# Moving the first normalisation of an audio block from VectorE to ScalarE

## The chip, the core and the metric

The kernel runs on one core of a Trainium2 chip. Its time is the device time of one execution in microseconds (us). The core has five engines that each run their own list of instructions in order and wait for each other through semaphores: TensorE (PE: matrix products and transposes; PEld are its weight loads), VectorE (DVE), ScalarE (ACT), GpSimd (POOL) and SyncE (SP), which here only issues transfers.

## The reference, cut to what matters

x has 32 rows (sequences) of 256 frames with 128 features. A tokeniser (a product over windows of five frames) makes 252 tokens of 128 features for each row. Attention with 8 heads and a mixture of 8 experts follow, each behind a normalisation, with a residual around each:

```
def _layernorm(x, axis=-1, eps=1e-05):
    m = jnp.mean(x, axis=axis, keepdims=True)
    v = jnp.var(x, axis=axis, keepdims=True)
    return (x - m) / jnp.sqrt(v + eps)
...
    h = _L0_tok_ref(x, L0_tok_W, L0_tok_b)
    h = h + _L0_attn_ref(_layernorm(h, axis=-1), L0_attn_w_qkv, L0_attn_w_out, L0_attn_b_out, L0_attn_gamma, L0_attn_beta)
    h = h + _L0_ffn_ref(_layernorm(h, axis=-1), L0_ffn_Wr, L0_ffn_br, L0_ffn_W1, L0_ffn_b1, L0_ffn_W2, L0_ffn_b2)
    return h
```

`_L0_attn_ref` normalises its input once more (so h is normalised twice ahead of the projections) and adds its own input back. The kernel folds both normalisations into one scale per token: `z = (h - m) * rstd[2 + n]` goes to the queries, keys and values, and `base = h * (1 + rstd[n]) - m * rstd[n] + bias` is what the attention's result is added to. The change is about how z is made.

## The kernel before, in words

The 32 rows go through a software pipeline of steps. A step i works on several rows at once: it makes queries and keys of row i, the scores of row i-2 (for their maximum, `row_max`), the transposed scores of row i-4 (`scores_T`, `exp_scores`, `keep_causal`), the output projection and the second normalisation's factors of row i-5, the second normalisation itself (`normalise2`) and the expert choice of row i-6, and the scatter of row i-7 into expert bins. Steps 0 to 2 (`filling`) have an order of their own; from step 3 on each engine goes through eight slots hd = 0 to 7, one for each head, and the other work stands at fixed slots, written out by hand in each engine's `step`. So nothing but this order and the semaphores says what an engine does next. Steps 0 to 31 take a new row in, steps 32 to 38 drain; from step 33 on, and after the pipeline, the experts' tiles are computed.

What the change and the prediction touch, in a step i:

- POOL, slot 7 of step i-1: `norm_factor2` (L539 to L544, factors of the second normalisation), behind `keep_causal` (L505) of head 7. Then, in step i: `keep_causal` of head 0, and in slot 1 `norm_factors(i)` (L515 to L523): mean and variance of row i become rstd (signalled by `pool_rstd` at L520), then the residual's bias neg_mr (L522) and scale one_r (L523), signalled together by `pool_sc`.
- DVE, behind slot 3: `normalise(i, 0)` and `normalise(i, 1)` (L899) make z of the two halves of row i.
- ACT, slot 3: the exponentials of head 3 (L612), `normalise2` of row i-6 (L688), which writes into rec. In slot 6: zT_copy (L623) and `residual(i)` (L681), in slot 7 qk_copy (L633), and `exp_scores` of head 7.
- PE, slot 4: `z3_transpose` (L1344), which waits for `normalise2`, and behind it the second part of the tokeniser's product (`conv`, L1216), and in slot 5 the transposed scores (L1282, L1284) that the exponentials of head 5 wait for. In slot 6 `z_transpose(i)` (L1235) waits for z, and `project_qk` (L1244) follows it.

All engines are in order, so what stands behind a waiting instruction waits too. In the filling steps DVE makes z of the next row as soon as its factors are there; ACT copies the next row's transposed input (L618), from which PE computes that row's tokens.

Of the kernel before, what the change touches and what calls it, by code (L numbers as in the profile page):

```python
# [22 lines left out]
ALU = mybir.AluOpType  # L23
ACT = mybir.ActivationFunctionType
# [8 lines left out]
def build(nc, x, tok_w, tok_b, w_qkv, w_out, b_out, gamma, beta, w_r, b_r, w_1, b_1, w_2, b_2, out):  # L33
# [3 lines left out]
    HALF = T // 2  # L37
# [32 lines left out]
    with ExitStack() as ctx:  # L70
        def sb(name, shape, dt=F32):
            return ctx.enter_context(nc.sbuf_tensor(name, shape, dt))
# [48 lines left out]
        h = sb("h", [128, 2, 2, D])  # L121
# [3 lines left out]
        rstd = sb("rstd", [128, 2, 4])  # L125
        one_r = sb("one_r", [128, 2])
        neg_m = sb("neg_m", [128, 2])
        neg_mr = sb("neg_mr", [128, 2])
        base_h = sb("base_h", [128, 2, D])
        base = sb("base", [128, NB, 2, D])  # L130
        z = sb("z", [128, 2, 2, D])
# [177 lines left out]
        def filling(i):  # L309

            return isinstance(i.k, int) and i.n < 3
# [145 lines left out]
        def _(pool):  # L457
# [50 lines left out]
            def norm_factors(b):  # L508

                c = b.r % 2  # L510
                wait(pool, mv_sb, b)
                wait(pool, z_sb, b.lag(2), per=2)
                wait(pool, base_part, b.lag(1), per=2)
                wait_apart(pool)
                g.tensor_scalar(var_e[0:HALF, 0:2], mv[0:HALF, c, :, 1], 1.0, EPS, ALU.mult, ALU.add)  # L515
                g.tensor_scalar(neg_m[0:HALF], mv[0:HALF, c, :, 0], -1.0, 0.0, ALU.mult, ALU.add)
                g.tensor_scalar(var_e[0:HALF, 2:4], mv[0:HALF, c, :, 1], 1.0 + EPS, EPS * EPS, ALU.mult,
                                ALU.add).then_inc(pool_var, 1)
                wait(pool, pool_var, b)
                g.tensor_tensor(rstd[0:HALF, c, :], var_e[0:HALF], neg_half[0:HALF], ALU.pow).then_inc(pool_rstd, 1)  # L520
                wait(pool, pool_rstd, b)
                g.tensor_tensor(neg_mr[0:HALF], neg_m[0:HALF], rstd[0:HALF, c, 0:2], ALU.mult)  # L522
                g.tensor_scalar(one_r[0:HALF], rstd[0:HALF, c, 0:2], 1.0, 1.0, ALU.mult, ALU.add).then_inc(pool_sc, 1)  # L523

            def add_bias(b):
# [79 lines left out]
        def _(act):  # L605
# [9 lines left out]
            def xT_copy(b):  # L615
                wait(act, xT_ps, b)
                wait(act, conv_ps, b.lag(2))
                a.copy(xT[:, b.r % 2, :], ps[:, M0, 0:TIN]).then_inc(xT_sb, 1)  # L618
# [51 lines left out]
            def z3T_copy(b):  # L670
                wait(act, z3T_ps, b)
                wait(act, lg_ps, b.lag(2))
                a.copy(z3T[:, b.r % 2, :], ps[:, M0, 0:T]).then_inc(z3T_sb, 1)

            def residual(b):

                c = b.r % 2
                wait(act, pool_sc, b)
                wait(act, base_sb, b.lag(1))
                for n in range(2):  # L680
                    a.activation(base_h[0:HALF, n], h[0:HALF, c, n], ACT.Identity, bias=neg_mr[0:HALF, n:n + 1],  # L681
                                 scale=one_r[0:HALF, n:n + 1]).then_inc(base_part, 1)

            def normalise2(b):
# [44 lines left out]
            def step(i):  # L729
                s, b, u, r = i.lag(3), i.lag(4), i.lag(5), i.lag(6)  # L730
                if filling(i):
                    xT_copy(i.lag(-1))
                    if i.n > 0:
                        second_parts(i.lag(1))
                        v_copy(i.lag(1))
                    residual(i)
                    zT_copy(i)
                    qk_copy(i)
                    return first_parts(i)
                for hd in range(HEADS):  # L740
# [15 lines left out]
                    if hd == 0:  # L756
                        if i.lag(-1).live():
                            xT_copy(i.lag(-1))
                        if i.lag(1).live():
                            second_parts(i.lag(1))  # L760
                    if hd == 3 and r.live():
                        normalise2(r)
                    if hd == 6 and i.live():
                        zT_copy(i)
                        residual(i)
# [16 lines left out]
        def _(dve):  # L782
# [104 lines left out]
            def token_moments(b):  # L887
# [2 lines left out]
                wait_apart(dve)  # L890
                v.bn_aggr(mv[0:HALF, c, 0, :], stats[0:HALF, 0, :])
                v.bn_aggr(mv[0:HALF, c, 1, :], stats[0:HALF, 1, :]).then_inc(mv_sb, 1)

            def normalise(b, n):
                c = b.r % 2
                if n == 0:
                    wait(dve, pool_rstd, b)
                    wait(dve, zT_ps, b.lag(2))
                v.tensor_scalar(z[0:HALF, c, n], h[0:HALF, c, n], mv[0:HALF, c, n, 0:1],  # L899
                                rstd[0:HALF, c, 2 + n:3 + n], ALU.subtract, ALU.mult).then_inc(z_sb, 1)  # L900

            def prob_sums(b):

# [214 lines left out]
            def step(i):  # L1118
# [7 lines left out]
                def turn(*work):  # L1126
                    for stage, b, *rest_of in work:
                        if b.live():
                            stage(b, *rest_of)

                t = i.lag(-1)
                if filling(i):
                    if i.n == 0:
                        turn((normalise, i, 0), (normalise, i, 1))
                    turn((phase_differences, t), (third_parts, j), (tokens, t), (token_stats, t), (token_moments, t))
                    if i.n < 2:
                        turn((normalise, t, 0), (normalise, t, 1))
                    turn((first_rest, i))
                    for hd in range(HEADS):
                        turn((row_max, n, hd))  # L1140
                    return turn((second_max, n), (max_part1, n), (max_part2, n))
# [3 lines left out]
                tiles(1)  # L1145
                turn((row_max, n, 2), (positions, q), (own_position, q))
                tiles(2)
                turn((slot_sum, q), (row_max, n, 3), (slot_number, q), (normalise, i, 0), (normalise, i, 1))
                tiles(3)
                turn((prob_sums, u), (divide, u), (row_max, n, 4))  # L1150
                tiles(4)
# [389 lines left out]
```

## Time and profile before

| | |
|---|---|
| median of 3 runs | 540.33 us (538.69 to 543.21) |
| profiled execution, its own time | 541.9 us |
| its span, first to last instruction | 540.1 us |
| PE / PEld busy | 457.7 us (85%) / 386.1 us (71%) |
| DVE busy | 426.4 us (79%) |
| POOL busy | 404.7 us (75%) |
| ACT busy | 341.2 us (63%) |
| chain that ended last, largest shares | PE 61%, DVE 10%, issue 8%, DMA 6% |

Busy shares are averages over a filling part, a steady part (about 60 to 380 us, where the engines are fullest) and a tail of expert tiles. The views that the prediction reads are the timeline (instructions of an engine in order of time, with the idle time before them in brackets and what ended it), the chain that ended last, and tables of busy time and granted clock by stretches.

### The profile page before, as it was taken

What the parts mean: (1) busy time and instruction counts of PE and PEld (TensorE: products, weight loads), DVE (VectorE), ACT (ScalarE), POOL (GpSimd) and SP (SyncE); (2) the same over time, 40 slices, a digit from 0 to 9 for tenths busy, and PEclk for the clock granted to TensorE, in tenths of its full rate; (3) what the DMA queues carried; (4) which work ended last, traced back from release to release, by engine and by line L of the source; (5) the groups of instructions that cost most, each with busy time, mean ns of one, the idle gap of its engine ahead of it and who ended that gap; (6) DMA issues with size and microseconds to landing.
All of it is one profiled execution on the core that took longest, in us unless ns stands there. A gap on an engine that the chain in (4) does not pass through costs nothing.

```text
span 540.1 us, 17004 instructions
## 1 busy us (share of the span) xinstructions
PE 457.7 (85%) x4265; PEld 386.1 (71%) x4265; DVE 426.4 (79%) x1604; ACT 341.2 (63%) x910; POOL 404.7 (75%) x800
## 2 busy tenths in 40 slices
PE   4668899999999999999999999998789866667660
PEld 3456688888888888888888888887676655455540
DVE  6356888998999999999999999998866767477560
ACT  1242678777787887788877788877736632454430
POOL 5321467988888888998898999899746777577774
PEclk9997999999999999999999999999958965698885
DMA  3043555464554444544445544444505334755520
GB/s 88 0 126 97 159 160 160 128 168 128 146 147 129 126 126 144 145 143 129 135 121 145 150 135 125 135 123 116 150 26 145 84 91 134 195 154 149 150 73 13
DMA packets 63366, 67.50 MB, mean 125 GB/s; under 512 B 35139, under 2 KB 54351, under 8 KB 63314
## 3 DMA queue, kind: packets, MB, share of 16 engines
q1 hardware_dynamic: 56402, 53.92, 36.3%
q0 software_dynamic: 6336, 12.47, 6.9%
q10 hardware_dynamic: 576, 0.53, 0.3%
q8 instruction: 20, 0.33, 0.3%
q14 instruction: 32, 0.26, 0.2%
HBM read 40.46 MB, written 26.48 MB: 124 GB/s over the span
## 4 chain that ended last, share of the span: by engine, by line
PE 61%; DVE 10%; issue 8%; DMA 6%; SPq 5%; DVEq 4%; POOL 3%; ACT 3%; POOLq 0%; ACTq 0%
PE ps L1216 10%; PE ps L1244 5%; PE ps L1295 5%; PE ps L1282 5%; SPq L418 5%; DMA K<-splits 4%; PE ps L1268 4%; PE ps L1270 4%; PE ps L1399 4%; DVEq L332 3%; PE ps L1266 3%; PE ps L1410 3%; PE ps L1251 2%; PE ps L1284 2%; PE ps L1319 2%
## 5 line engine op out<-in xcount | busy, mean ns | idle before, releaser
L839 DVE TENSOR_REDUCE nmax<-ps 126x3 f32<-126x378 f32 x256 | 136.6, 545 | 17.8 <-PE ps L1270 15.3
L612 ACT ACTIVATE P<-ps 126x378 f32<-126x378 f32 x256 | 123.4, 483 | 39.5 <-PE ps L1284 38.8
L505 POOL TENSOR_SCALAR_AFFINE_SELECT P<-P 126x252 f32<-126x252 f32 x256 | 104.9, 420 | 37.3 <-ACT P L612 34.0
L571 POOL DMA_INDIRECT out_dram<-y,tile_in x70 | 70.2, 1002 | 26.0 <-issue 17.2
L563 POOL DMA_INDIRECT bins<-rec,slot x64 | 67.0, 1046 | 17.8 <-issue 12.5
L1282 PE MATMUL ps<-Q,K 99*126 99x252 bf16 x256 | 72.8, 285 | 0.0
L1270 PE MATMUL ps<-causal,ident_bf 126*126 126x252 bf16 x256 | 72.3, 282 | 0.0
L1268 PE MATMUL ps<-K,Q 96*126 96x252 bf16 x256 | 72.1, 282 | 0.0
L1266 PE MATMUL ps<-K,Q 96*126 96x126 bf16 x256 | 60.3, 235 | 11.8 <-DMA K<-splits 8.9
L1399 PE MATMUL ps<-tT,expert 128*128 128x128 f32 x140 | 38.2, 362 | 27.8 <-DVE expert L1058 23.4
L1284 PE MATMUL ps<-Q,K 99*126 99x126 bf16 x256 | 56.3, 220 | 0.0
L1399 PEld LDWEIGHTS ps<-tT,expert 128*128 128x128 f32 x140 | 26.3, 234 | 38.0 <-DVE expert L1058 32.4
L704 ACT ACTIVATE hidT<-ps,expert 128x128 f32<-128x128 f32 x70 | 25.7, 367 | 34.5 <-PE ps L1399 33.1
L1266 PEld LDWEIGHTS ps<-K,Q 96*126 96x126 bf16 x256 | 35.5, 139 | 16.4 <-DMA K<-splits 8.6
L1216 PE MATMUL ps<-tok_w_sb,xD 128*126 128x128 f32 x320 | 43.4, 285 | 1.5 <-DVE xD L799 1.5
L1058 DVE COPY expert<-experts 128x385 f32 x70 | 26.5, 381 | 22.4 <-issue 22.4
L1216 PEld LDWEIGHTS ps<-tok_w_sb,xD 128*126 128x126 f32 x320 | 40.5, 201 | 1.8 <-DVE o_bias L831 1.8
L1295 PE MATMUL ps<-P,V 126*32 126x252 f32 x512 | 41.7, 398 | 0.0
L681 ACT ACTIVATE base_h<-h,neg_mr,one_r 126x128 f32<-126x128 f32 x64 | 28.1, 486 | 18.5 <-POOL base L530 16.1
L1282 PEld LDWEIGHTS ps<-Q,K 99*126 99x126 bf16 x256 | 35.5, 139 | 5.2 <-issue 1.2
L1284 PEld LDWEIGHTS ps<-Q,K 99*126 99x126 bf16 x256 | 35.9, 140 | 2.1
L1268 PEld LDWEIGHTS ps<-K,Q 96*126 96x126 bf16 x256 | 36.6, 143 | 0.2
(176 smaller groups left out, 1318.4 us busy)
## 6 DMA issues: line engine op xcount, KB each, us to landing
splits<-parts SPq DMA_DIRECT2D x96, 126.0 KB, 2.4
Q<-splits SPq DMA_DIRECT2D x96, 126.0 KB
K<-splits SPq DMA_DIRECT2D x96, 126.0 KB
tile_in<-bins SPq DMA_DIRECT2D x70, 129.0 KB, 2.4
xt<-in_x_dram SPq DMA_DIRECT2D x32, 128.0 KB, 2.9
out_dram<-y,tile_in POOLq DMA_INDIRECT x70, 2.5
experts<-in_L_ffn_W_dram SPq DMA_DIRECT2D x2, 512.0 KB
bins<-rec,slot POOLq DMA_INDIRECT x64
```

The lines of the kernel that those rows point to most:

```text
L505: g.affine_select(out=diag, in_=diag, compare_op=ALU.is_ge, fill=0.0, base=0, pattern=[[0, 2], [1, HALF]], channel_multiplier=-1).then_inc ...
L571: g.indirect_dma_start(out.rearrange("b t u -> (b t) u"), bass.IndirectOffsetOnAxis(ap=tile_in[:, t % RING, IDCOL:REC].bitcast(I32), axis= ...
L612: a.activation(P[0:HALF, hd, :], ps[0:HALF, TRN + hd % 2, 0:TRI], ACT.Exp).then_inc(exp_sb, 1)
L839: v.tensor_reduce(nmax[0:HALF, b.r % 2, :, 0, hd], ps[0:HALF, NAT + hd % 2, 0:TRI].rearrange("p (c s) -> p c s", c=3), AX.X, ALU.max, nega ...
L1216: last = mm(ps[0:HALF, M1, at:at + D], source[:, first + k:first + k + HALF], w, start=(k == 0), stop=(k == len(weights) - 1), skip_group_ ...
L1266: mm(ps[0:HALF, bank, 0:HALF], Q[0:ROWS, c, hd, 0:HALF], K[0:ROWS, c, hd, 0:HALF], start=True, stop=False, skip_group_check=True)
L1268: mm(ps[0:HALF, bank, HALF:TRI], Q[0:ROWS, c, hd, HALF:T], K[0:ROWS, c, hd, :], start=False, stop=False, skip_group_check=True)
L1270: mm(bass_diag(ps[0:HALF, bank, 0:TRI]), ident_bf[0:HALF, 0:HALF], causal[0:HALF], start=False, stop=True, skip_group_check=True).then_inc ...
L1282: mm(ps[0:HALF, bank, 0:T], K[0:MROWS, c, hd, 0:HALF], Q[0:MROWS, c, hd, :], start=True, stop=True, skip_group_check=True)
L1284: mm(ps[0:HALF, bank, T:TRI], K[0:MROWS, c, hd, HALF:T], Q[0:MROWS, c, hd, HALF:T], start=False, stop=True, skip_group_check=True).then_in ...
L1295: mm(ps[32 * g:32 * g + 32, AV, s * T:(s + 1) * T], V[0:HALF, c, 0, 4 * s + g, :], P[0:HALF, 4 * s + g, 0:T], start=True, stop=False, skip ...
L1399: mm(ps[:, bank_hid(t), 0:128], expert[:, t % 4, 0:D], tT[:, t % 2, :], start=True, stop=True).then_inc(hid_ps, 1)
```

## The change

z is no longer made by DVE from the mean and rstd, but by ACT, as scale times h plus bias, in a new function `normalise` that stands at the start of each filling step and, from step 3 on, in slot 3 ahead of `normalise2`. The bias that it needs, minus mean times rstd of the double normalisation, is made by POOL in the same instruction as the residual's bias: neg_mr gets a second pair of columns. DVE's `normalise` goes, in the filling steps and behind slot 3.

```diff
-        neg_mr = sb("neg_mr", [128, 2])
+        neg_mr = sb("neg_mr", [128, 2, 2])
...
-                g.tensor_tensor(neg_mr[0:HALF], neg_m[0:HALF], rstd[0:HALF, c, 0:2], ALU.mult)
+                g.tensor_tensor(neg_mr[0:HALF], neg_m[0:HALF, None, :].to_broadcast([HALF, 2, 2]),
+                                rstd[0:HALF, c, :].rearrange("p (a n) -> p a n", a=2), ALU.mult)
...
+            def normalise(b):
+                c = b.r % 2
+                wait(act, pool_sc, b)
+                wait(act, zT_ps, b.lag(2))
+                for n in range(2):
+                    a.activation(z[0:HALF, c, n], h[0:HALF, c, n], ACT.Identity, bias=neg_mr[0:HALF, 1, n:n + 1],
+                                 scale=rstd[0:HALF, c, 2 + n:3 + n]).then_inc(z_sb, 1)
...
                 if filling(i):
+                    normalise(i)
                     xT_copy(i.lag(-1))
...
-                    if hd == 3 and r.live():
-                        normalise2(r)
+                    if hd == 3:
+                        if i.live():
+                            normalise(i)
+                        if r.live():
+                            normalise2(r)
...
-            def normalise(b, n):
-                c = b.r % 2
-                if n == 0:
-                    wait(dve, pool_rstd, b)
-                    wait(dve, zT_ps, b.lag(2))
-                v.tensor_scalar(z[0:HALF, c, n], h[0:HALF, c, n], mv[0:HALF, c, n, 0:1],
-                                rstd[0:HALF, c, 2 + n:3 + n], ALU.subtract, ALU.mult).then_inc(z_sb, 1)
...
-                    if i.n == 0:
-                        turn((normalise, i, 0), (normalise, i, 1))
...
-                    if i.n < 2:
-                        turn((normalise, t, 0), (normalise, t, 1))
...
-                turn((slot_sum, q), (row_max, n, 3), (slot_number, q), (normalise, i, 0), (normalise, i, 1))
+                turn((slot_sum, q), (row_max, n, 3), (slot_number, q))
```

The order on ACT, in a step of the steady part, from the copy of the values (slot 3) to the exponentials of head 5. Before (P is written by the exponentials, rec by `normalise2`):

```order
L649 COPY V<-ps 126x16x16
L612 ACTIVATE P<-ps 126x378
L688 ACTIVATE rec<-rec,neg_mz,rstd 126x128 x2
L612 ACTIVATE P<-ps 126x378
L673 COPY z3T<-ps 128x252
L612 ACTIVATE P<-ps 126x378
```

and with the change:

```order
L650 COPY V<-ps 126x16x16
L613 ACTIVATE P<-ps 126x378
L681 ACTIVATE z<-h,neg_mr,rstd 126x128 x2
L697 ACTIVATE rec<-rec,neg_mz,rstd 126x128 x2
L613 ACTIVATE P<-ps 126x378
L674 COPY z3T<-ps 128x252
L613 ACTIVATE P<-ps 126x378
```

The two instructions that make z now stand between the exponentials of head 3 and `normalise2`.

The order on ACT at the start, the filling steps 0 and 1. Before:

```order
L618 COPY xT<-ps 128x256 x2
L681 ACTIVATE base_h<-h,neg_mr,one_r 126x128 x2
L623 COPY zT<-ps 128x2x126
L633 ACTIVATE qk<-ps,qk_bias 128x252 x2
L640 CAST parts<-qk 128x504
L618 COPY xT<-ps 128x256
```

and with the change:

```order
L619 COPY xT<-ps 128x256
L681 ACTIVATE z<-h,neg_mr,rstd 126x128 x2
L619 COPY xT<-ps 128x256
L690 ACTIVATE base_h<-h,neg_mr,one_r 126x128 x2
L624 COPY zT<-ps 128x2x126
L634 ACTIVATE qk<-ps,qk_bias 128x252 x2
L641 CAST parts<-qk 128x504
L681 ACTIVATE z<-h,neg_mr,rstd 126x128 x2
L619 COPY xT<-ps 128x256
```

Each copy of the next row's input (xT) now stands behind z of this row.

## Rows read from the trace of the kernel before

**Rows 1.** Table of stretches: PE, PEld, DVE, ACT, POOL busy, clock, DMA share, GB/s.
```profile
200.00:300.00 100.00, 99.54 (x1055) 86.03 (x1054) 93.89 (x366) 78.86 (x209) 90.11 (x193) 1.00 0.47 137
```

**Rows 2.** Timeline of ACT, steady part: start, duration (us), instruction, [idle before].
```profile
226.37 0.49 ACT L612 ACTIVATE P<-ps 126x378 f32<-126x378 f32 x1 [0.82 <-PE ps L1284]
...
229.18 0.88 ACT L681 ACTIVATE base_h<-h,neg_mr,one_r 126x128 f32<-126x128 f32 x2 [0.72 <-POOL base L530]
229.96 0.81 ACT L633 ACTIVATE qk<-ps,qk_bias 128x252 f32<-128x252 f32 x2
230.67 0.48 ACT L612 ACTIVATE P<-ps 126x378 f32<-126x378 f32 x1
...
235.29 0.86 ACT L688 ACTIVATE rec<-rec,neg_mz,rstd 126x128 f32<-126x128 f32 x2
...
237.94 0.49 ACT L612 ACTIVATE P<-ps 126x378 f32<-126x378 f32 x1 [0.90 <-PE ps L1284]
```

**Rows 3.** Timeline of POOL, the same step.
```profile
231.32 0.40 POOL L505 TENSOR_SCALAR_AFFINE_SELECT P<-P 126x252 f32<-126x252 f32 x1
...
232.02 0.67 POOL L540 TENSOR_SCALAR var_e<-mv 126x2 f32<-126x2 f32 x1
...
233.56 0.63 POOL L544 TENSOR_TENSOR neg_mz<-neg_m,rstd 126x2 f32<-126x2 f32 x1
...
236.59 0.19 POOL L522 TENSOR_TENSOR neg_mr<-neg_m,rstd 126x2 f32<-126x2 f32 x1
236.75 0.19 POOL L523 TENSOR_SCALAR one_r<-rstd 126x2 f32<-126x2 f32 x1
```

**Rows 4.** Timeline of PE, the same step.
```profile
229.04 0.59 PE L1244 MATMUL ps<-zT,w_k 128*128 128x252 f32 x2
...
236.21 0.43 PE L1344 MATMUL ps<-ident,rec 126*128 126x126 f32 x2
```

**Rows 5.** The two instructions one_r of steps 6 and 31.
```profile
84.00 0.19 POOL L523 TENSOR_SCALAR one_r<-rstd 126x2 f32<-126x2 f32 x1
...
L523 POOL TENSOR_SCALAR one_r<-rstd x32: 191/191/281, 16.5 to 374.6; 126x2 f32<-126x2 f32 x32
```

**Rows 6.** Groups by line: z on DVE (total busy, mean ns, idle before).
```profile
L899 DVE TENSOR_SCALAR z<-h,mv,rstd 126x128 f32<-126x128 f32 x64 | 19.8, 352 | 7.6 <-POOL rstd L520 6.1
```

**Rows 7.** Timeline of DVE, the steady step.
```profile
231.96 0.68 DVE L872 TENSOR_TENSOR rest<-qk,parts 128x504 f32<-128x504 f32 x1
```

**Rows 8.** Filling: timeline of ACT (first row), then pieces of the chain of waits.
```profile
16.68 0.88 ACT L681 ACTIVATE base_h<-h,neg_mr,one_r 126x128 f32<-126x128 f32 x2 [2.28 <-POOL one_r L523]
...
14.91 1.57 PE ps L1216 x6
...
17.73 0.51 DVE z L899 x2
```

**Rows 9.** Timeline of PE: stretches of idle time and what ended them.
```profile
27.20 1.22 PE L1251 MATMUL ps<-w_v,zT 128*126 128x128 f32 x4 [1.48 <-ACT xT L618]
36.15 0.70 PE L1251 MATMUL ps<-w_v,zT 128*126 128x128 f32 x4 [1.62 <-ACT xT L618]
44.51 0.36 PE L1266 MATMUL ps<-K,Q 96*126 96x126 bf16 x1 [2.41 <-DVE nmax L839]
393.18 0.36 PE L1266 MATMUL ps<-K,Q 96*126 96x126 bf16 x1 [2.45 <-DMA K<-splits]
487.26 0.49 PE L1399 MATMUL ps<-tT,expert 128*128 128x128 f32 x2 [1.48 <-DVE expert L1058]
```

**Rows 10.** Table of stretches, PE alone: length, busy (instructions), granted clock, DMA.
```profile
44.00:46.00 2.00, 1.37 (x7) 0.61 0.78 233
392.00:400.00 8.00, 6.82 (x47) 0.54 0.03 10
488.00:490.00 2.00, 2.00 (x11) 0.54 0.51 130
490.00:492.00 2.00, 1.42 (x7) 0.61 0.73 213
```

More of the change, by code:

```diff
@@ L680, in residual @@
                 for n in range(2):
-                    a.activation(base_h[0:HALF, n], h[0:HALF, c, n], ACT.Identity, bias=neg_mr[0:HALF, n:n + 1],
+                    a.activation(base_h[0:HALF, n], h[0:HALF, c, n], ACT.Identity, bias=neg_mr[0:HALF, 0, n:n + 1],
                                  scale=one_r[0:HALF, n:n + 1]).then_inc(base_part, 1)
```

## The prediction

> **What bounds the kernel now.** I read first the table of stretches for 200 to 300 us: PE is busy 99.54 us of 100, DVE 93.89, POOL 90.11, ACT 78.86, at the full clock [rows 1]. So by busy time ACT has most room and DVE little, and moving z from DVE to ACT looks like relief. Busy time doesn't say who waits for whom, so I read the timelines of one steady step side by side. The rows to see:
>
> - ACT starts the exponentials of head 7 at 230.67, comes to `normalise2` (slot 3 of the next step) at 235.29 and to the exponentials of head 5 at 237.94, where it waited for PE [rows 2].
> - POOL starts `keep_causal` of head 7 at 231.32, right behind those exponentials (0.48 long), and works without a pause through both factor functions until one_r ends at 236.75 + 0.19 = 236.94 [rows 3].
> - PE transposes what `normalise2` made at 236.21, 0.06 after ACT ended it (235.29 + 0.86 = 236.15), with no idle time marked [rows 4].
>
> The period is (374.6 - 84.00) / 25 = 11.62 us, from one_r of step 6 to one_r of step 31 [rows 5].
>
> **The wait that the change adds.** z on ACT waits for `pool_sc`, that is for one_r. ACT gets there at 235.29, but one_r ends at 236.94: ACT stands still for 1.65 us. Then z takes 0.88 (the residual is the same form of instruction, two in 0.88 [rows 2]). Only then `normalise2` runs. DVE could wait for rstd without harm, since what stood behind it on DVE was not what PE wanted next; on ACT, `normalise2` stands behind the wait, PE waits for it in slot 4, and behind that transpose PE has the tokeniser's second part and the transposed scores of heads 5 to 7. ACT's exponentials wait for those, and POOL for the exponentials. The circle closes, since POOL's `keep_causal` of head 7 is ahead of its factor functions. One turn of it is one step, and its length, by the rows:
>
> - from the start of exponentials 7 to the end of one_r: 236.94 - 230.67 = 6.27 [rows 2, 3]
> - hand-over to ACT 0.06 (taken from ACT to PE above), z 0.88, `normalise2` 0.86, hand-over to PE 0.06: 1.86 [rows 2, 4]
> - from PE's transpose to exponentials 5: 237.94 - 236.21 = 1.73 [rows 2, 4]
> - from exponentials 5 to 7: 230.67 - 226.37 = 4.30 [rows 2]. In this stretch the residual waited 0.72 for POOL's bias sum, which will be early. The next copy (229.96) can't start before PE ended its product at 229.04 + 0.59 = 229.63 [rows 4], so I take 0.3 off: 4.0. The ends are 3.6 and 4.3.
>
> Sum 13.86, against 11.62: 2.24 more in each of 25 periods, 56.0 us.
>
> **The other parts.**
> - Behind the last affected one_r (step 31) the transpose comes 1.86 after it; now it comes 0.73 before it (236.21 against 236.94). So another 2.6 enters the drain.
> - Filling step 0: z waits for one_r, and the copy of the next input stands behind it. One_r releases ACT at 16.68 [rows 8]; z 0.88 and a copy of some 0.4 (half of the 0.81 for two [rows 2]) let PE start the next row's product at about 18.0, not 14.91. The 0.51 of z on DVE, which is in today's chain ahead of PE's second part, goes: 3.1 - 0.5 = 2.6.
> - Filling steps 1 and 2: ACT's copy xT ends PE's wait, in the first two of [rows 9], and z stands in front of it: 0.86 each, 1.7.
> - Steps 3 to 5 have no `normalise2` and steps 32 to 38 no z: nothing, except what shows in slots 4 to 7 (0 to 1 us; I take 0).
> - neg_mr with four columns in place of two: 0.19 for two [rows 3]; rstd's neighbours of such width cost no more by any visible row, so between 0 and another 0.19 in each step; I take 0. The upper end is 5 us, in the range.
> - DVE gives back z, 0.352 each [rows 6]. In the circle above DVE doesn't stand, so this gives nothing; its cover is PE and POOL, and it would count only if DVE set the pace (below).
>
> With the clock as it is: 541.9 (the profiled execution's own time) + 56.0 + 2.6 + 2.6 + 1.7 = 604.8. That execution is 1.6 above the median of 540.33, so 603 for the median.
>
> The rows price z at 0.88 on ACT against two of 0.352 on DVE, and the wait at more than either. The Trainium skill (ScalarE: Activation LUTs, Rules for kernel authors) speaks against the change as well: plain multiplies and additions belong on VectorE, not ScalarE. The trace agrees in direction (0.88 against 0.70 busy). By that rule alone the sum would be 0.18 for 32 steps, 6 us, 546; the wait, of which it is no part, makes the rest.
>
> **The clock.** While ACT is held, PE runs out of work. From exponentials 7 it is at its transpose after 236.21 - 230.67 = 5.54; the input will be there after 6.27 + 1.86 = 8.13. That is 2.6 us of idle PE in each step, or 2.3 if exponentials 7 come 0.3 nearer to PE's own work. What did the granted clock do behind such pauses? Behind 2.41 and 2.45 it was at its lower level, 1.2 GHz: 0.61 on average in 44 to 46, 0.54 in 392 to 400. Behind 1.48 and 1.62 early on it stayed up; behind 1.48 in the tail it fell [rows 9, 10]. So a pause of 2.3 to 2.6 lies where it fell twice out of twice, though the neighbourhood is denser here. How long it stays low: 0.54 and 0.61 over two stretches of 2 us is 3.4 us at half speed; 0.54 over 8 us is 7.4 us [rows 10]. PE's work behind the pause is in the circle, so 3.4 us at half speed leave 1.7 us of it undone. I take a fall in six of ten of the 26 steps: 26 x 0.6 x 1.7 = 26.5. The ends are no fall (0) and a fall in each with 7.4 us (26 x 3.7 = 96).
>
> Forecast: 603 + 26.5 = 630.
>
> **The rivals.**
> - *The clock holds.* The pause is just under 2.41, between dense work. Then 603, and with the ends of the terms 592 to 610. Chance 0.22.
> - *The clock stays low for longer.* A fall in each step of at least two such stretches: 603 + 26 x 3.4 = 691; cases from 660 up. Against it: a slower PE eats its own next pause, since POOL's part keeps its length. Chance 0.12.
> - *POOL's part gets shorter.* L540 and L544 took 0.67 and 0.63 where like instructions take 0.19, the first beside DVE's L872 (231.96 to 232.64) [rows 3, 7]. With one or both undisturbed the circle is 0.45 to 0.9 shorter, and the pause 1.4 to 1.8: 603 - 12 to 603 - 23, 580 to 591. Against it: DVE's L872 follows the same exponentials and `row_max` 7 in both kernels, so the meeting stays. The Trainium skill (SBUF — State Buffer, the single rule) has VectorE with two inputs from SBUF and GpSimd lock each other out; by it, too, the change could win this only by shifting L872. Chance 0.08.
> - *Only ACT's own time counts.* If POOL ran ahead by 1.65, z would cost 0.88 in 26 steps and the filling: 540.3 + 23 + 4.3 = 568. Against it: POOL can't be ahead of the exponentials that it follows. Chance 0.03.
> - *Faster: DVE sets the pace.* If PE's scores waited for `row_max` and this for z, DVE's 0.70 [rows 6] in 29 steps would come off: 540.3 - 20 = 520. It decides once DVE has no idle time and PE has some; DVE is at 94%, PE at 99.5% [rows 1], and it needs ACT's wait to cost nothing. Chance 0.03.
> - *No change*: gains and losses cancel, or the two orders come to the same. Chance 0.02.
>
> **How the numbers follow.** The forecast has 0.50 (612 to 660), the rivals 0.22, 0.12, 0.08, 0.03, 0.03 and 0.02. The range 584 to 668 leaves out about 0.2: most of the low-clock case, part of the short-POOL case and the last three. The runs before lie within 0.5% of their median, so 1% can be told from no change: faster 0.03, same 0.02, slower 0.95.
>
> **What would show it.** In the profile after: ACT idle ahead of z, released by one_r (L523 before), 1.3 to 1.7 us in each of 26 steps; PE idle 2.3 to 2.6 ahead of the transpose of rec; one_r to one_r 13.9 us where the clock is 1.00, longer where it isn't; POOL waiting for the exponentials of head 7; clock in 100 to 400 well under 1.00. The forecast is wrong if the clock is 1.00 there (first rival), if the period is under 13 us (POOL's part shorter), or if ACT's wait is there and PE has no pause: then something else covers it that I don't see.

## The result and the profile after

| | before | after |
|---|---|---|
| median of the runs timed together | 541.22 us (538.69 to 543.21) | 641.82 us (635.28 to 645.11) |
| profiled execution, own time / span | 541.9 / 540.1 us | 635.28 / 633.5 us |
| step 6's one_r to step 31's, per step | 11.62 us [rows 5] | 14.95 us |

The ratio is 1.179, with an interval of 1.172 to 1.187; the run of 645.11 counts as a slow one and isn't in it. The medians are 100.6 us apart. The prediction had 630, in a range of 584 to 668. The profiled execution is the fastest of the changed kernel's, so the traces differ by less than the medians: 93.4 us.

The page's first two parts, busy time (share of the span) and instructions by engine, and the granted clock in 40 slices:

```profile
PE 488.7 (77%) x4265; PEld 412.8 (65%) x4265; DVE 408.2 (64%) x1540; ACT 366.8 (58%) x974; POOL 399.4 (63%) x800
PEclk9566999999999779797989888898989797578985
```

ACT has 26 us more busy time and DVE 18 less, as the diff says. PE has 31 more (488.7 against 457.7) for the same 4265 products, at a lower clock. Still all five have lower shares than before: each waits more. From about 205 us on full speed is no longer held. The table of stretches (PE, PEld, DVE, ACT, POOL busy, clock, DMA share, GB/s; the row from 200 to 300 answers [rows 1]):

```profile
0.00:60.00 60.00, 35.99 (x156) 28.89 (x157) 26.38 (x69) 16.49 (x39) 17.19 (x53) 0.66 0.24 69
...
100.00:200.00 100.00, 83.24 (x893) 71.44 (x894) 74.10 (x293) 72.73 (x190) 73.18 (x159) 1.00 0.41 118
200.00:300.00 100.00, 83.59 (x759) 73.19 (x757) 65.75 (x254) 63.64 (x165) 65.15 (x144) 0.86 0.34 99
300.00:400.00 100.00, 85.39 (x811) 74.32 (x815) 66.97 (x264) 66.40 (x172) 65.75 (x142) 0.90 0.36 103
```

From 100 to 200 the clock is full and PE still loses 16 us in 100; from 200 on it loses clock as well. PE's busy time hides that: 83.6 us hold 759 instructions where 83.2 held 893. Three groups by line (count, total busy, mean ns of one, idle time before them and its main releaser) name the waits:

```profile
L681 ACT ACTIVATE z<-h,neg_mr,rstd 126x128 f32<-126x128 f32 x64 | 28.1, 486 | 54.4 <-POOL one_r L524 54.4
L1345 PE MATMUL ps<-ident,rec 126*128 126x126 f32 x64 | 14.3, 307 | 64.4 <-ACT rec L697 64.3
L505 POOL TENSOR_SCALAR_AFFINE_SELECT P<-P 126x252 f32<-126x252 f32 x256 | 100.7, 404 | 112.1 <-ACT P L613 110.5
```

ACT waits for POOL's one_r, PE for ACT's rec, and POOL for ACT's exponentials P. That is the circle. Two steps of it in the timelines of ACT, POOL and PE (start, duration, instruction, [idle before]); they answer [rows 2 to 4]:

```profile
285.47 0.49 ACT L613 ACTIVATE P<-ps 126x378 f32<-126x378 f32 x1 [1.19 <-PE ps L1285]
...
291.80 0.49 ACT L613 ACTIVATE P<-ps 126x378 f32<-126x378 f32 x1
...
298.53 0.88 ACT L681 ACTIVATE z<-h,neg_mr,rstd 126x128 f32<-126x128 f32 x2 [1.59 <-POOL one_r L524]
299.32 0.86 ACT L697 ACTIVATE rec<-rec,neg_mz,rstd 126x128 f32<-126x128 f32 x2
...
301.97 0.49 ACT L613 ACTIVATE P<-ps 126x378 f32<-126x378 f32 x1 [0.90 <-PE ps L1285]
```
```profile
292.45 0.40 POOL L505 TENSOR_SCALAR_AFFINE_SELECT P<-P 126x252 f32<-126x252 f32 x1 [3.88 <-ACT P L613]
...
298.15 0.20 POOL L522 TENSOR_TENSOR neg_mr<-neg_m,rstd 126x4 f32<-126x4 f32 x1
298.31 0.19 POOL L524 TENSOR_SCALAR one_r<-rstd 126x2 f32<-126x2 f32 x1
...
306.53 0.40 POOL L505 TENSOR_SCALAR_AFFINE_SELECT P<-P 126x252 f32<-126x252 f32 x1 [1.45 <-ACT P L613]
...
312.17 0.19 POOL L524 TENSOR_SCALAR one_r<-rstd 126x2 f32<-126x2 f32 x1
```
```profile
283.44 0.43 PE L1345 MATMUL ps<-ident,rec 126*128 126x126 f32 x2 [2.38 <-ACT rec L697]
283.71 1.41 PE L1217 MATMUL ps<-tok_w_sb,xD 128*126 128x128 f32 x10
...
300.23 0.43 PE L1345 MATMUL ps<-ident,rec 126*128 126x126 f32 x2 [2.32 <-ACT rec L697]
300.50 1.26 PE L1217 MATMUL ps<-tok_w_sb,xD 128*126 128x128 f32 x10
```

one_r ends at 298.50 and z starts at 298.53; exponentials of head 7 end at 292.29 (291.80 + 0.49) and `keep_causal` starts at 292.45. PE's ten products took 1.41 behind the first pause and 1.26 behind the second. From transpose to transpose the first step is 16.79 us, the next (300.23 to 314.10) 13.87. Of the 25 periods from step 6 to 31, by the transposes on PE, 16 are 13.8 to 14.0 and 9 are 16.75 to 16.9; nothing lies between. A long one, seen in PE's table of stretches (busy, clock, DMA share, GB/s):

```profile
204.00:206.00 2.00, 0.93 (x8) 1.00 0.64 212
206.00:208.00 2.00, 2.00 (x14) 0.55 0.81 237
208.00:210.00 2.00, 2.00 (x12) 0.50 0.16 53
210.00:212.00 2.00, 2.00 (x9) 0.50 0.22 65
212.00:214.00 2.00, 2.00 (x23) 0.75 0.00 0
214.00:216.00 2.00, 2.00 (x36) 1.00 0.19 59
```

Behind the pause that ended at 205.07 (step 14's), the clock was at its lower level, 1.2 GHz (0.50), from 206.2 to about 213, 6.8 us: the stretches from 206 to 214 lack 0.45 + 0.50 + 0.50 + 0.25 of full speed, 1.70 times 2 us = 3.4 us of work at full clock. The answers to [rows 5], the two one_r in POOL's timeline, are

```profile
91.96 0.19 POOL L524 TENSOR_SCALAR one_r<-rstd 126x2 f32<-126x2 f32 x1
...
465.64 0.19 POOL L524 TENSOR_SCALAR one_r<-rstd 126x2 f32<-126x2 f32 x1
```

(465.64 - 91.96) / 25 is the 14.95 of the table.

### The profile page after: what moved, and what is told of

Its sections match the earlier page's. It is cut to its first block, busy times and chain, and to the rows that moved or that the text cites. A ratio compares the mean times of both kernels' runs of the same rounds, so it can differ in the third digit from the quotient of the medians.

```text
span 633.5 us, 17009 instructions
## 1 busy us (share of the span) xinstructions
PE 488.7 (77%) x4265; PEld 412.8 (65%) x4265; DVE 408.2 (64%) x1540; ACT 366.8 (58%) x974; POOL 399.4 (63%) x800
## 4 chain that ended last, share of the span: by engine, by line
PE 40%; POOL 17%; issue 13%; DVE 13%; ACT 8%; DVEq 3%; DMA 2%; POOLq 1%; SPq 1%; ACTq 0%
PE ps L1217 7%; PE ps L1245 7%; POOL rstd L520 4%; ACT rec L697 4%; POOL rstd L543 3%; DVE nmax L852 3%; PE ps L1335 3%; ACT z L681 3%; PE ps L1400 3%; DVEq L332 3%; PE ps L1269 2%; PE ps L1355 2%; PE ps L1271 2%; PE ps L1283 2%; POOL var_e L541 2%
## 5 line engine op out<-in xcount | busy, mean ns | idle before, releaser
L505 POOL TENSOR_SCALAR_AFFINE_SELECT P<-P 126x252 f32<-126x252 f32 x256 | 100.7, 404 | 112.1 <-ACT P L613 110.5
L1283 PE MATMUL ps<-Q,K 99*126 99x252 bf16 x256 | 76.3, 298 | 0.0
L1269 PE MATMUL ps<-K,Q 96*126 96x252 bf16 x256 | 75.4, 295 | 0.0
L1271 PE MATMUL ps<-causal,ident_bf 126*126 126x252 bf16 x256 | 74.8, 292 | 0.0
L1345 PE MATMUL ps<-ident,rec 126*128 126x126 f32 x64 | 14.3, 307 | 64.4 <-ACT rec L697 64.3
L890 DVE TENSOR_TENSOR common<-ps,tok_b_sb 126x128 f32<-126x128 f32 x32 | 9.3, 292 | 83.9 <-PE ps L1217 83.9
L681 ACT ACTIVATE z<-h,neg_mr,rstd 126x128 f32<-126x128 f32 x64 | 28.1, 486 | 54.4 <-POOL one_r L524 54.4
L1345 PEld LDWEIGHTS ps<-ident,rec 126*128 126x128 f32 x64 | 6.6, 144 | 71.7 <-ACT rec L697 71.7
L1267 PEld LDWEIGHTS ps<-K,Q 96*126 96x126 bf16 x256 | 37.9, 148 | 10.2 <-DMA K<-splits 5.1
L634 ACT ACTIVATE qk<-ps,qk_bias 128x252 f32<-128x252 f32 x64 | 26.7, 468 | 28.0 <-PE ps L1245 28.0
```

Source lines behind the costliest of these rows:

```text
L505: g.affine_select(out=diag, in_=diag, compare_op=ALU.is_ge, fill=0.0, base=0, pattern=[[0, 2], [1, HALF]], channel_multiplier=-1).then_inc ...
L1267: mm(ps[0:HALF, bank, 0:HALF], Q[0:ROWS, c, hd, 0:HALF], K[0:ROWS, c, hd, 0:HALF], start=True, stop=False, skip_group_check=True)
L1269: mm(ps[0:HALF, bank, HALF:TRI], Q[0:ROWS, c, hd, HALF:T], K[0:ROWS, c, hd, :], start=False, stop=False, skip_group_check=True)
L1271: mm(bass_diag(ps[0:HALF, bank, 0:TRI]), ident_bf[0:HALF, 0:HALF], causal[0:HALF], start=False, stop=True, skip_group_check=True).then_inc ...
L1283: mm(ps[0:HALF, bank, 0:T], K[0:MROWS, c, hd, 0:HALF], Q[0:MROWS, c, hd, :], start=True, stop=True, skip_group_check=True)
```

## The experiments

Theory: the circle (ACT waits for one_r with `normalise2` behind it) costs about 56 us, the clock's falls behind PE's pauses another 26. Rivals: the 0.88 of z on ACT is the cost; DVE's relief counts; the falls are no cost of their own. Each variant is compared with the kernel before on the same chip; its median there was 540.8 to 542.1 us. "Period" is from one transpose of rec on PE to the next, the mean of the 25 from step 6 to 31 in the profiled execution (before: 11.6); where there are two kinds, the mean of each. The pause is that of steps 7 to 30.

| variant | median, us | ratio (interval) | period | PE's pause |
|---|---|---|---|---|
| the change | 641.8 | 1.179 (1.172 to 1.187) | 13.9 / 16.8 | 2.3 to 2.4 |
| the wait alone | 580.6 | 1.073 (1.065 to 1.080) | 13.1 | 1.6 |
| the time alone, no wait | 562.5 | 1.038 (1.031 to 1.045) | 12.2 | 0.4 to 0.7 |
| `normalise2` first | 562.0 | 1.039 (1.032 to 1.047) | 12.1 | none |
| z in slot 5 | 543.1 | 1.002 (0.999 to 1.006) | 11.7 | none |
| only from step 3 on | 632.2 | 1.165 (1.156 to 1.174) | 13.9 / 16.8 | 2.3 to 2.4 |
| only steps 0 to 2 | 548.5 | 1.012 (1.008 to 1.016) | 11.6 | none |
| the change, pause filled | 607.1 | 1.119 (1.112 to 1.124) | 13.9 | 1.0 to 1.1 |
| the change, factors first | 563.2 | 1.039 (1.033 to 1.045) | 12.2 | 0.4 to 0.7 |
| before, two pauses filled | 539.3 | 0.997 (0.994 to 1.000) | | |
| slot 5, two pauses filled | 541.9 | 1.001 (0.997 to 1.006) | | |

### The wait alone

DVE makes z as before; ACT only waits for one_r ahead of `normalise2`.

```diff
-                    if hd == 3 and r.live():
-                        normalise2(r)
+                    if hd == 3:
+                        if i.live():
+                            wait(act, pool_sc, i)
+                        if r.live():
+                            normalise2(r)
```

> The kernel before, with z still on VectorE; ScalarE alone gets one wait more, for the factors of this row (pool_sc), in slot 3 ahead of normalise2, in every step that takes a row in from step 3 on. Theory 1 (a circle from the exponentials of head 7 through GpSimd's factors, ScalarE's wait, normalise2, TensorE's transpose and the next exponentials): the wait does the harm by itself. The circle is the changed kernel's without the 0.8 to 0.9 us of z: 13.0 us from step to step where the clock is full, TensorE pausing 1.5 us ahead of its transpose; 541 + 25 x 1.4 = 575 us, and up to 590 if the clock falls behind such pauses. Theory 2 (what costs is ScalarE's time for z, 0.88 us in each step): no instruction is added, so about 541 us.

580.63 us: 39 us for a wait that has no work of its own. Timelines of ACT and PE in one step, then the stretch from 200 to 300:

```profile
226.32 0.88 ACT L688 ACTIVATE rec<-rec,neg_mz,rstd 126x128 f32<-126x128 f32 x2 [1.59 <-POOL one_r L523]
```
```profile
227.25 0.43 PE L1347 MATMUL ps<-ident,rec 126*128 126x126 f32 x2 [1.62 <-ACT rec L688]
```
```profile
200.00:300.00 100.00, 87.17 (x923) 75.22 (x924) 81.74 (x321) 71.01 (x184) 77.34 (x166) 1.00 0.41 121
```

ACT's wait is 1.59, as in the change, and the period of 13.12 is the change's 13.89 less 0.77 for z. The clock stays at 1.00 over 25 pauses of 1.5 to 1.7. In step 31 the pause was 2.13, ending at 410.97, and there the clock did fall (PE's stretch: busy, clock, DMA share, GB/s):

```profile
412.00:414.00 2.00, 2.00 (x13) 0.50 0.76 234
```

### The time alone

z from step 3 on is made in the same slot with the previous row's factors, so it doesn't wait for one_r; these values are not the reference's.

```diff
-                wait(act, pool_sc, b)
+                early = isinstance(b.k, int) and b.n < 3
+                if early:
+                    wait(act, pool_sc, b)
+                else:
+                    wait(act, h_sb, b)
+                    wait(act, pool_sc, b.lag(1))
...
-                    a.activation(z[0:HALF, c, n], h[0:HALF, c, n], ACT.Identity, bias=neg_mr[0:HALF, 1, n:n + 1],
-                                 scale=rstd[0:HALF, c, 2 + n:3 + n]).then_inc(z_sb, 1)
+                    a.activation(z[0:HALF, c, n], h[0:HALF, c, n], ACT.Identity,
+                                 bias=neg_mr[0:HALF, 1, n:n + 1] if early else rstd[0:HALF, 1 - c, n:n + 1],
+                                 scale=rstd[0:HALF, c if early else 1 - c, 2 + n:3 + n]).then_inc(z_sb, 1)
```

> The changed kernel, but from step 3 on z is made with the factors of the row before (its scale, and that row's rstd as the bias), so that ScalarE waits for the tokens of this row and for the factors of the last one, which are long there; the values of z are not the reference's from row 3 on. All instructions are there, in the same order; only the wait is gone. Theory 1 (the circle through the wait): TensorE's pause of 2.4 us ahead of the transpose shrinks to 0.9 or less, the clock stays up in the steady part, steps take 11.5 to 12.3 us; what is left is the filling part (7 to 8 us) and 0 to 0.8 us in each of 25 steps: 548 to 570 us. Theory 2 (ScalarE's own time for z, or any cost of these instructions): as the changed kernel, 635 to 645 us.

562.52 us. ACT goes through z and `normalise2` without a wait, and PE still pauses a little (ACT of one step, PE of another):

```profile
247.24 0.87 ACT L686 ACTIVATE z<-h,rstd 126x128 f32<-126x128 f32 x2
248.01 0.86 ACT L703 ACTIVATE rec<-rec,neg_mz,rstd 126x128 f32<-126x128 f32 x2
```
```profile
224.52 0.43 PE L1351 MATMUL ps<-ident,rec 126*128 126x126 f32 x2 [0.69 <-ACT rec L703]
```

So there is a second circle, through ACT's own list: exponentials 7 to the end of `normalise2` took 6.54, then 0.06, 1.73 and 3.91 to exponentials 7 again, 12.2 in all against 11.6 before. The values of this variant are not the reference's, but the period comes out the same where they are (factors made earlier, below). The time alone costs 20 us (6.7 of them in the filling, below), the wait alone 39. With the 35 of the clock's falls (measured below) these make 94 of the 100. That is bookkeeping and not a split into independent parts: the time alone has the length of the second circle, while in the first one z adds 0.77 a step, 19 us.

### Normalise2 first

```diff
                     if hd == 3:
-                        if i.live():
-                            normalise(i)
                         if r.live():
                             normalise2(r)
+                        if i.live():
+                            normalise(i)
```

> The changed kernel with the two calls in slot 3 the other way round: normalise2 first, then the wait and z. ScalarE does all the same work. Theory 1 (what hurts is that normalise2, which TensorE wants next, stands behind the wait): the transpose starts on time, and only the exponentials of head 4 and 5 come 0.8 to 1.7 us later, of which 0.9 is covered by ScalarE's idle time there: steps of 11.5 to 12.3 us, clock full, and the filling part as in the changed kernel: 548 to 568 us. Theory 2 (ScalarE's time) or a theory by which the length of ScalarE's wait is what counts wherever it stands: 600 us or more.

561.96 us. PE's pause ahead of the transpose is gone; ACT waits for one_r behind `normalise2`:

```profile
248.62 0.43 PE L1345 MATMUL ps<-ident,rec 126*128 126x126 f32 x2
```
```profile
249.43 0.88 ACT L681 ACTIVATE z<-h,neg_mr,rstd 126x128 f32<-126x128 f32 x2 [0.86 <-POOL one_r L524]
```

Wait and time now lie ahead of exponentials 4, the copy of z3T and exponentials 5; PE waits for that copy in 24 steps, 12.1 us in all. Swapping the two calls recovers 80 of the 100 us and not the rest.

### z in slot 5

ACT makes z two slots later, behind the copy of z3T and ahead of exponentials 5; DVE makes z of rows 0 to 2 as before.

```diff
+                    if hd == 5 and i.live():
+                        normalise(i)
...
-                    if hd == 3:
-                        if i.live():
-                            normalise(i)
-                        if r.live():
-                            normalise2(r)
+                    if hd == 3 and r.live():
+                        normalise2(r)
```

> z on ScalarE, but in slot 5, behind the copy of z3T and ahead of the exponentials of head 5, where ScalarE was idle for 0.9 us; in steps 0 to 2 VectorE makes z of rows 0 to 2 as in the kernel before. Theory 1: one_r has ended 0.1 us before ScalarE gets there, z fills the idle time, nobody waits; steps of 11.5 us, 537 to 544 us. If VectorE's load had part in the pace (0.7 us less in each step), it would be faster than before by up to 20 us; TensorE at 99.5% busy speaks against it. Theory 2 (ScalarE's own time of 0.88 us counts in each step): 541 + 29 x 0.88 = 566 us.

543.1 us, ratio 1.002: no difference that can be measured. ACT's timeline and the stretch that answers [rows 1]:

```profile
248.31 0.88 ACT L681 ACTIVATE z<-h,neg_mr,rstd 126x128 f32<-126x128 f32 x2
249.24 0.49 ACT L613 ACTIVATE P<-ps 126x378 f32<-126x378 f32 x1
```
```profile
200.00:300.00 100.00, 99.52 (x1056) 85.97 (x1054) 89.09 (x349) 86.50 (x226) 89.27 (x192) 1.00 0.47 137
```

No wait ahead of z, which fits into the 0.90 that ACT waited ahead of exponentials 5 before [rows 2]. DVE is relieved as in the change, 93.89 to 89.09 busy, ACT has 7.6 more, and PE does 1056 instructions instead of 1055. DVE's relief is worth nothing here, and ACT's added time costs nothing where ACT is idle. It is a narrow fit: one_r ends at 248.28 in this step, 0.03 ahead of z.

### From step 3 on only, and in the filling only

Each keeps DVE's `normalise` for the other steps (the filling order of DVE, or its turn behind slot 3, as before).

```diff
                 if filling(i):
-                    normalise(i)
                     xT_copy(i.lag(-1))
```

> z on ScalarE in slot 3 from step 3 on, as in the changed kernel, but in steps 0 to 2 VectorE makes z of rows 0 to 2 as in the kernel before. Theory 1 (circle in the steady part, and a filling part that pays for itself alone): steps of 13.8 us at the full clock and 16.8 where the clock falls, in some 9 to 12 of 25; the changed kernel's time without the 7.7 us of the filling part: 625 to 637 us. A theory by which the slow start (clock, first rows) causes what comes later expects clearly less, under 600 us.

632.22 us; PE's first transpose of rec (step 6) starts at 84.56, against 83.71 before and 93.89 in the change; 10 of 25 periods are long. The two halves make 90.4 and (next) 6.7, together 97 of the 100.6.

```diff
-                    if hd == 3:
-                        if i.live():
-                            normalise(i)
-                        if r.live():
-                            normalise2(r)
+                    if hd == 3 and r.live():
+                        normalise2(r)
```

> The other half: z on ScalarE in steps 0 to 2 alone, on VectorE from step 3 on. Theory 1: the filling part is 7 to 8 us longer, 4.3 from the copy of the next input behind z and the rest from the lower clock there, and the steps are those of the kernel before: 547 to 551 us. If the longer start were absorbed by the waits for transfers that follow: 541 to 545 us.

548.54 us, 6.7 more than before, with steps of 11.6 as before. PE's timeline in the filling:

```profile
30.49 1.22 PE L1257 MATMUL ps<-w_v,zT 128*126 128x128 f32 x4 [2.24 <-ACT xT L619]
```

That pause answers the 1.48 of [rows 9]: 0.76 longer.

### The change with PE's pause filled

Twelve products of constants (bf16, 252 columns) into a part of a PSUM bank that nothing reads stand ahead of the wait for rec, in steps 6 to 31.

```diff
             def z3_transpose(b):
-                wait(pe, z3_sb, b, per=2)
-
                 wait(pe, v_sb, b.lag(-5))
                 wait(pe, h2_sb, b)
+                if not isinstance(b.k, int) or b.n < NB - 6:
+                    for _ in range(BUSY):
+                        mm(ps[0:HALF, M0, 2 * D:2 * D + 2 * HALF], ident_bf[0:HALF, 0:HALF],
+                           causal[0:HALF].rearrange("p c s -> p (c s)")[:, 0:2 * HALF], start=True,
+                           stop=True, skip_group_check=True)
+                wait(pe, z3_sb, b, per=2)
```

> The changed kernel with 12 more matrix products on TensorE (bf16, 126 x 252, into columns of PSUM that nothing reads) ahead of the wait for normalise2's result, in steps 6 to 31: some 1.3 us of work within the 2.4 us that TensorE pauses there. The path through the wait is not touched. Theory 1 for the clock (it falls because the pause is 2.4 us long in one piece): the pause left is 1.0 to 1.1 us, the clock is 1.00 from 100 to 450 us, every step takes 13.9 us: 606 to 616 us. Rival (the 16.8 us steps come from something else, a GpSimd or transfer delay, and the clock only reads low beside it): 635 to 645 us, or more for the added work.

607.12 us (606.83 to 608.37). More work on PE, and 35 us less. PE's timeline and the stretch:

```profile
202.35 1.45 PE L1345 MATMUL ps<-causal,ident_bf 126*126 126x252 bf16 x12
...
204.89 0.43 PE L1350 MATMUL ps<-ident,rec 126*128 126x126 f32 x2 [1.09 <-ACT rec L698]
```
```profile
200.00:300.00 100.00, 92.12 (x967) 80.97 (x967) 74.24 (x292) 71.83 (x187) 73.45 (x160) 1.00 0.39 112
```

All 25 periods are 13.8 to 14.0, on average 13.89 like the change's short ones, the clock is 1.00 from 60 to 400, and what is left of the pause is 1.1. This is the circle without falls: 65 us over before, and the falls are the other 35 by the medians. The spans of the two profiled executions, 606.6 and 633.5 us, differ by 26.9; their steps 6 stand at 93.74 and 93.89, so this lies in the steady part, where nine long periods have 26.4 more than short ones.

### The change with the factors made earlier

POOL makes row i+1's factors in slot 7 of step i, ahead of `norm_factor2`, instead of row i's in slot 1 of step i; row 0's come ahead of the pipeline.

```diff
-                    if hd == 1 and i.live():
-                        norm_factors(i)
...
                     if hd == 7:
+                        if i.lag(-1).live():
+                            norm_factors(i.lag(-1))
...
+            norm_factors(Row(0, 0))
```

> The changed kernel, with GpSimd's norm_factors of row i+1 in slot 7 of step i, ahead of norm_factor2, in place of slot 1 of step i+1. ScalarE's order is the changed kernel's. Theory 1 (the circle): one_r comes 2.8 us earlier than ScalarE wants it, its wait ahead of z is gone; what is last is then rstd2 for normalise2, 5.7 to 5.8 us behind the exponentials of head 7, and the step takes 12.2 to 12.7 us: with the filling part 560 to 580 us. A theory in which ScalarE's place in slot 3 is bad whatever GpSimd does expects 600 us or more; one in which the wait alone is the cost expects 549 us.

563.19 us. one_r comes before ACT gets to z, and `norm_factor2` is still in time. Timelines of POOL, ACT and PE:

```profile
247.29 0.18 POOL L524 TENSOR_SCALAR one_r<-rstd 126x2 f32<-126x2 f32 x1
...
248.88 0.20 POOL L545 TENSOR_TENSOR neg_mz<-neg_m,rstd 126x2 f32<-126x2 f32 x1
```
```profile
248.41 0.86 ACT L682 ACTIVATE z<-h,neg_mr,rstd 126x128 f32<-126x128 f32 x2
```
```profile
250.10 0.43 PE L1346 MATMUL ps<-ident,rec 126*128 126x126 f32 x2 [0.68 <-ACT rec L698]
```

The period is that of the time alone (12.16 in most steps of both) by another edit, and here with the right values: with POOL out of the circle, ACT's own list is the circle.

### Two pauses of the kernel before filled

The same twelve products (`busy`) ahead of the scores of row 0, head 2, and of row 31, head 0, where the clock fell at 44 and 392 [rows 9, 10]; once on the kernel before, once on z in slot 5.

```diff
             def scores(b, hd):
 
+                if isinstance(b.k, int) and b.n == 0 and hd == 2:
+                    busy(AV, 12)
+                if isinstance(b.k, int) and b.n == NB - 1 and hd == 0:
+                    busy(MID, 12)
```

> The kernel before, with 12 idle-time products on TensorE (bf16, 126 x 252, 1.3 us, their results are read by nobody) at the two places where it paused 2.4 us in one piece and the clock fell: ahead of the third head's scores of row 0 in step 2, and ahead of the scores of row 31 in step 33. Theory 1 for the clock (a pause of 2.4 us lets it fall, one of 1.1 us doesn't): it stays at 1.00 from 42 to 52 and from 392 to 409 us, which gives 1 to 2.5 us at the start and 2 to 5 us in step 33 and behind: 533 to 539 us. Rival (those stretches are paced by VectorE or by transfers, whatever the clock): 540 to 543 us.

> z on ScalarE in slot 5 from step 3 on (VectorE in steps 0 to 2), with the same two groups of idle-time products on TensorE. Theory 1: as the kernel before with these products, since in slot 5 z costs nothing: 533 to 540 us, and no difference between the two beyond 0.5%. If VectorE's relief of 0.7 us in each step were worth anything once the clock holds, it would be faster than the other by over 3 us.

539.32 us, ratio 0.9965 (0.9935 to 0.9995), and 541.85, ratio 1.001 (0.997 to 1.006). The first gains 0.3 to 3.5 us by its interval, less than expected; the second nothing measurable, so DVE's relief shows no gain here either. The profiled execution of the first took 545.38 us, 6 more than its median, so its trace can't say where a gain would be. In it the clock fell before the filled place: it was 0.65 from 34 to 38 us, around a pause of 1.62 that ended at 36.60, and 0.50 up to 46, and the twelve products took 2.73 instead of 1.45. In that of the second (536.12 us) the stretches that answer the falls at 44 and 392 of [rows 10] are

```profile
44.00:54.00 10.00, 8.59 (x67) 1.00 0.31 92
...
392.00:400.00 8.00, 6.09 (x51) 0.83 0.30 85
```

Here the clock held at 44 and fell later than before at 392. So a filled pause held the clock in one trace and not in the other, and neither version clearly beats the kernel before.

## Why the prediction came out as it did

**The circle: right.** Predicted 13.86 a step, measured 13.89 on average over the 16 short periods. 25 times 2.27 more than 11.62 is 56.7 us, against 56.0. For the step from 300.23 to 314.10, piece by piece:

| piece | predicted | measured |
|---|---|---|
| transpose to exponentials 5 | 1.73 | 1.74 (300.23 to 301.97) |
| exponentials 5 to 7 | 4.0 | 3.90 (301.97 to 305.87) |
| exponentials 7 to the end of one_r | 6.27 | 6.49 (305.87 to 312.36) |
| one_r to the next transpose | 1.86 | 1.74 (312.36 to 314.10) |

Exponentials 7 to one_r is 0.22 longer, as POOL now waits 0.40 for DVE's mean (mv) inside it, of which a shorter L541 (0.53 for 0.67) gives some back; the slower GpSimd instructions that a rival wanted shortened are still there (0.53 and 0.63). The wait alone and the factors made earlier confirm the circle from both sides: take z's time out and it is 13.1, take POOL out and it is 12.2.

**ACT's wait and PE's pause: right.** 1.3 to 1.7 was said, 1.59 in the rows above; 2.3 to 2.6 was said, 2.29 to 2.40 measured in steps 7 to 30 (2.06 in step 6 and 2.90 in step 31).

**The clock: wrong in both factors, and by luck near in sum.** I took a fall in 15.6 of 26 steps at 1.7 us each. There were 9 in the 25 periods, and each cost 2.93 (16.8 less 13.9): 26.4 us against 26.5. The step that failed is the length of the low stretch, which I read from two stretches of 2 us as 3.4 us; it was 6.8, near the 7.4 that I had kept as an end. The 3.4 is that of the sparse tail (488 to 492). Behind the fall at 44 the trace before has 0.61, 0.50, 0.50 and 0.69 in four stretches of 2 us, 6.8 us, and behind the one at 392 the clock was low up to 409.6, so the rows quoted ended before the clock rose. That the sum fits is the two misses cancelling, and only in the profiled execution, the fastest: by the medians the falls cost 34.7 (641.8 less 607.1), 8 more than the 26.5.

One reading behind it was wrong as well. "Behind 1.48 early on it stayed up" rests on a clock column of 1.00. But the product behind that pause took 1.22 [rows 9], just what it took in the changed kernel at a granted 0.50 (below), and 0.70 nine us later. So PE was slow there whatever the column says, and that row shows nothing of what a pause of 1.48 does.

In the long step above, 2.43 of the loss is between exponentials 5 and 7 (6.33 against 3.90), 0.29 between transpose and exponentials 5 (2.03 against 1.74), and 0.21 from exponentials 7 to the end of one_r (6.70 against 6.49). Filling the pause showed that the falls are a cost of their own: 607.1, where the sum without falls said 603, short by the 3.7 of the filling part that follows.

**The filling: too small.** 4.3 was said. Step 6's one_r starts at 91.96 instead of 84.00, 8.0 later; by the medians of the filling alone it is 6.7. The three terms themselves came out: from step 0's one_r to step 1's it is 11.20 instead of 8.68, 2.5 more where 2.6 was said, and the two pauses ahead of xT are 0.76 longer each, 2.24 and 2.38 instead of 1.48 and 1.62, where 0.86 was said. What was put at nothing is the clock behind them. PE's products for the values and its next transpose of z, before and after, and PE's stretch from 38 to 42 in both:

```profile
39.55 0.41 PE L1235 MATMUL ps<-ident,z 126*128 126x126 f32 x2 [0.93 <-DVE h L879]
```
```profile
30.18 1.22 PE L1252 MATMUL ps<-w_v,zT 128*126 128x128 f32 x4 [2.24 <-ACT xT L619]
...
40.34 1.22 PE L1252 MATMUL ps<-w_v,zT 128*126 128x128 f32 x4 [2.38 <-ACT xT L619]
...
45.91 0.65 PE L1236 MATMUL ps<-ident,z 126*128 126x126 f32 x2 [0.93 <-DVE h L892]
```
```profile
38.00:42.00 4.00, 2.60 (x18) 1.00 0.36 103
```
```profile
38.00:42.00 4.00, 1.66 (x8) 0.62 0.36 109
```

From the one product to the transpose it was 3.40 before (36.15 [rows 9] to 39.55) and is 5.57 (40.34 to 45.91): 2.2 more, at the lower clock, which lasted here from 39 to 59 us. Of the remaining 1.8, 1.4 lie between the one_r of steps 3 and 4. I had the clock's falls only in the steady part. The clock column makes more of this than it cost, with 0.66 instead of 0.94 over the first 60 us: up to about 31 us it reads 0.50 now and 1.00 before, while the same products took the same time (1.22 at 27.20 and at 30.18).

**The drain: right in size.** From step 31's one_r to the end of the span it is 633.5 - 465.64 = 167.9 us, against 540.1 - 374.6 = 165.5 before: 2.4, where 2.6 was said. 2.1 of it is the transpose, which starts 1.74 behind the end of one_r (467.57) and before stood 0.35 ahead of it (374.44). From there to the end the two traces take 165.9 and 165.7, but over all variants that stretch goes from 164 to 168, so a fit to 0.2 says little.

The trace then adds up: 8.0 up to step 6, 56.7 for the circle and 26.4 for the falls in 25 periods, 2.4 behind them: 93.5, and the profiled executions are 93.4 apart. By the prediction's terms it should have been 4.3 + 56.0 + 26.5 + 2.6 = 89.4. The medians are 100.6 apart. The runs of the change spread from 635 to 645, those with the pause filled only from 606.8 to 608.4. I take the spread to be the number of falls, which at 2.93 each would be some 12 in the median run (34.7 / 2.93, an estimate). The mean granted clock of the runs fits that, 0.865 in the fastest and 0.856 to 0.858 in the others, but no trace of a run of 642 or 645 is here to show it.

**neg_mr with four columns: right.** 0.20 against 0.19 [rows 3].

**ACT's own time.** The rival of 568 assumed that POOL would be early. It wasn't, but when I made it so the kernel took 563. The Trainium skill (ScalarE: Activation LUTs, Rules for kernel authors) keeps plain multiplies and additions off ScalarE. The runs agree in direction and not in the reason: z on ACT costs 0.88 a step busy, and that came to nothing in slot 5, 20 us in slot 3 without a wait (6.7 of them in the filling), and 100 with it.

**DVE's relief: right.** Slot 5 relieves DVE by 4.8 us in 100 and changes nothing in PE's 99.5.

## What to carry to other kernels

Ahead of a move of work to the engine with the lowest busy share, write down for its new place what its input waits for and what stands behind it on that engine: an in-order engine passes the wait on to everything behind it, and where the wait's source follows that engine itself, the step's length is the sum once round the circle, whatever the busy shares say. The same work was free two slots later, where the engine was idle anyway and its input was there. And a pause made on TensorE may be paid twice, first as time and then in the clock behind it, so a pause that can't be removed may be worth filling.

## What was not expected of the hardware

- The clock's answer to a pause isn't the same each time. In the change all nine falls in the 25 periods stand behind pauses of 2.38 to 2.40, the first behind step 14's, but seven pauses of 2.38 or 2.39 had none, nor had the nine of 2.06 to 2.34. In the variant with z on ACT only from step 3 on, the first fall was behind step 11's 2.38, and one stood behind 2.32 (at 355.18). In the wait alone it fell behind 2.13, shorter than eight of those nine. What decides between two pauses of such length stays open. Behind the 1.6 of the wait alone and the 1.1 of the filled pause the clock stayed full from 100 to 400, but in one trace of the kernel before with two pauses filled it fell around 1.62 at the start, where PE is sparser.
- A low stretch was 6.8 us in each of three long steps that I looked at (from 206, 222 and 438 us, by the full speed that they lack), about 0.4 of the step, and cost 2.9 us of step time. That is not its length everywhere: it was 3.4 us in the tail before and 20 us in the filling of the change (39 to 59), where PE has more idle time.
- A fall lengthens a step by less than the 3.4 us of work it leaves undone, since PE's products lie partly beside POOL's and ACT's part of the circle.
